# Where the expert weights and the first residual input are loaded in a fused attention and mixture-of-experts block

**Profile.** One profiled execution on the slowest core, in us unless ns is written; L12 is line 12 of the kernel. 1 busy time (PEld: TensorE's weight loads), 2 busy tenths in 40 slices (PEclk: granted clock), 3 DMA queues, 4 the chain that ended last, 5 costly groups with the idle time before them and its releaser, 6 DMA issues.

```text
span 1206.1 us, 18310 instructions
## 1 busy us (share of the span) xinstructions
PE 1102.0 (91%) x6056; PEld 529.5 (44%) x6080; DVE 896.4 (74%) x1095; ACT 712.2 (59%) x828; POOL 165.5 (14%) x153
## 2 busy tenths in 40 slices
PE   5499989998999999999988998999999899999986
PEld 4146433743335543333643743374333464333342
DVE  3176688769987689888677668865988757988856
ACT  4344568337884477886435346824788446788711
POOL 4220121102001011001013012020200101100000
PEclk9699999999999999999999999999999999999989
DMA  9911530064001550001153154016300135000000
GB/s 214 235 55 34 120 93 2 36 141 105 1 1 36 118 129 1 2 1 36 34 134 94 39 126 106 2 36 141 105 2 1 36 81 131 1 1 2 2 1 36
DMA packets 65678, 74.37 MB, mean 62 GB/s; under 512 B 14224, under 2 KB 48016, under 8 KB 65552
## 3 DMA queue, kind: packets, MB, share of 16 engines
q1 hardware_dynamic: 49968, 58.74, 19.2%
q0 software_dynamic: 13584, 11.54, 6.1%
q10 hardware_dynamic: 2000, 2.51, 0.7%
HBM read 25.58 MB, written 8.39 MB: 28 GB/s over the span
## 4 chain that ended last, share of the span: by engine, by line
PE 58%; DVE 25%; issue 8%; ACT 2%; POOL 2%; SPq 2%; DVEq 1%; DMA 1%; ACTq 0%; POOLq 0%
DVE psum_k L743 14%; PE sc L1053 13%; PE bank L1075 11%; PE sc L943 10%; PE sc L1192 7%; PE bank L943 7%; PE sc L1207 2%; DVE stats L819 2%; PE sc L1093 2%; DVE res L816 2%; SPq L364 2%; ACT prob L577 2%; PE bank L1093 2%; PE sc L1138 1%; POOL prob L467 1%
## 5 line engine op out<-in xcount | busy, mean ns | idle before, releaser
L577 ACT ACTIVATE prob<-sc 128x1024 f32<-128x1024 f32 x544 | 525.2, 1026 | 156.7 <-PE sc L1053 142.8
L743 DVE TENSOR_TENSOR psum_k<-psum_k,prob 128x2048 f32<-128x2048 f32 x170 | 395.6, 2327 | 5.1
L1053 PE MATMUL sc<-q_st,k_st 128*128 128x512 f32 x1088 | 334.3, 428 | 32.2 <-DMA q_st<-q_lo 16.3
L1053 PEld LDWEIGHTS sc<-q_st,k_st 128*128 128x128 f32 x1088 | 186.5, 191 | 279.8 <-ACT prob L577 180.2
L1075 PE MATMUL bank<-prob,v_sb 128*32 128x512 f32 x2176 | 289.1, 607 | 0.8 <-DVE ctxn L802 0.8
L467 POOL TENSOR_SCALAR_AFFINE_SELECT prob<-prob 128x1024 f32<-128x1024 f32 x64 | 88.0, 1419 | 605.6 <-ACT prob L577 605.5
L1192 PE MATMUL sc<-prob,w_sb 128*128 128x512 bf16 x488 | 117.9, 381 | 5.3 <-DVE prob L892 2.9
L743 DVE TENSOR_TENSOR psum_k<-prob 128x2048 f32<-128x2048 f32 x28 | 64.1, 2288 | 52.8 <-ACT prob L577 43.9
L1075 PEld LDWEIGHTS bank<-prob,v_sb 128*32 128x32 f32 x2176 | 43.8, 108 | 106.8 <-issue 89.9
L943 PE MATMUL bank<-q_st,wq_hi 128*128 128x512 f32 x240 | 81.0, 402 | 0.0
L609 ACT ACTIVATE prob<-sc 128x512 f32<-128x512 f32 x64 | 37.3, 597 | 68.1 <-PE sc L1192 68.0
(11 more groups left out here) (127 smaller groups left out, 998.6 us busy)
## 6 DMA issues: line engine op xcount, KB each, us to landing
q_st<-q_hi SPq DMA_DIRECT2D x128, 128.0 KB, 2.8
q_st<-q_lo SPq DMA_DIRECT2D x128, 128.0 KB, 2.8
res<-in_x SPq DMA_DIRECT2D x8, 1024.0 KB, 5.2
res<-ob_sb POOLq DMA_DIRECT2D x8, 1024.0 KB, 10.1
out_x<-res SPq DMA_DIRECT2D x32, 256.0 KB, 5.6
res<-in_xT SPq DMA_DIRECT2D x7, 1024.0 KB, 5.0
w_sb<-in_w POOLq DMA_DIRECT2D x8, 256.0 KB, 14.3
prob<-in_wqkvT ACTq DMA_DIRECT2D x4, 288.0 KB, 5.9
```

Of the source, the lines that this page charges most:

```text
L577: nc.scalar.activation(prob[t % NP][:, half * HW:(half + 1) * HW], score_half(q // TB, 2 * t + half).rearrange("p m n -> p (m n)"), ACT.Ex ...
L743: nc.vector.tensor_tensor(acc[:, :], first[:, :], prob[t % NP][:, :], ALU.add).then_inc(add_v, 1)
L1053: last = nc.tensor.matmul(dst, k_st[:, k * P:(k + 1) * P], q_st[slot][:, c * HJ:(c + 1) * HJ, at:at + P], start=True, stop=not shift)
```

**Starting point.**

- median of 3 runs: 1208.55 us (1206.21 to 1215.7)
- profiled execution: 1208.3 us, span 1206.1 us, mean granted clock 0.973
- TensorE, VectorE, ScalarE, GpSimd busy: 91%, 74%, 59%, 14% of the span
- TensorE waits for `q_st<-q_lo` DMAs in the first 170 us: 16.3 us in 6 waits
- DMAs of `stack_queries`, all blocks: x128 and x128, 128 KB each, median 2.8 us from issue to landing
- `res<-in_x`, all blocks: x8, 1024 KB each, median 5.2 us from issue to landing
- GpSimd masks of the third query tile: from 54.47 and from 58.60 us, 1.1 us each
- DMA moved, from 14 to 24, 38 to 44 and 50 to 60 us: 277, 247 and 238 GB/s

**Task.**

```python
def reference(x, Wqkv_w, Wqkv_b, out_w, out_b, router_w, w1, w2, w3):
    # x: (2, 2048, 512)
    x = layernorm(x + attention(x, Wqkv_w, Wqkv_b, out_w, out_b))
    return layernorm(x + moe(x, router_w, w1, w2, w3))

def attention(x, ...):
    qkv = einsum('bsd,ed->bse', x, Wqkv_w) + Wqkv_b     # 16 q heads, one k, one v
    scores = where(causal, einsum('bqhd,bkd->bhqk', q, k) / sqrt(32), min_val)
    return einsum('bsd,ed->bse', einsum('bhqk,bkd->bqhd', softmax(scores), v), out_w) + out_b

def moe(x, ...):
    top_scores, selected = top_k(x @ router_w.T, 2)      # 8 experts, FF = 128
    h = silu(xb @ w1b) * (xb @ w3b)                      # bf16, per expert
    return sum over the two of softmax(top_scores) * (h @ w2b)
```

**Patch.** GpSimd no longer issues the expert weights before the loop. It issues `w1` (four DMAs) behind the first query tile's masks of the first sequence, `w3` (four) behind the second's and `w2` (one) behind the third's. `add_bias` moves from behind the first query tile's masks of every block to behind the second's, ahead of `w3` in the first block; it waits there for the residual input. SyncE issues the first residual input behind the 32 DMAs of the first `stack_queries`, not ahead of them.

```diff
-            sp.wait_ge(first_low, 2 * DC)
+            stack_queries(0, 0)
             load_x(0, 0)
-            stack_queries(0, 0)
...
-            pool.wait_ge(first_in[DC - 1], 2 * 16)
-
-            for dst, src in ((w1_sb, w1), (w3_sb, w3)):
-                for c in range(DC):
-                    pool.dma_start(dst[:, :, c, :], src[:, c * P:(c + 1) * P, :].rearrange("e p f -> p e f")).then_inc(experts_in, 16)
-            pool.dma_start(w2_sb[:, :, :], w2.rearrange("e f d -> f e d")).then_inc(experts_in, 16)
...
+                def load_experts(part):
+
+                    with pool.If(b < B - 1):
+                        if part < 2:
+                            dst, src = ((w1_sb, w1), (w3_sb, w3))[part]
+                            for c in range(DC):
+                                pool.dma_start(dst[:, :, c, :], src[:, c * P:(c + 1) * P, :]
+                                               .rearrange("e p f -> p e f")).then_inc(experts_in, 16)
+                        else:
+                            pool.dma_start(w2_sb[:, :, :], w2.rearrange("e f d -> f e d")).then_inc(experts_in, 16)
...
                         if q == TB * g and g:
                             make_rstd(2 * g)
-                        if q == TB * g:
+                        if q == TB * g + 1:
                             add_bias(g)
+                        if q < 3:
+                            load_experts(q)
```

**Effect.** Change in run time: -0.43%.

The changed kernel takes 1204.03 us (median of 16 runs, 1200.93 to 1217.33) against 1211.43 us of the kernel before, timed beside it (16 runs, 1206.21 to 1220.69). The ratio is 0.9957, with a 95% interval from 0.9936 to 0.9978: 5.2 us faster, between 2.7 and 7.8 (the two medians by themselves lie 7.4 us apart). The profiled execution has a span of 1199.3 us at a mean granted clock of 0.978 (before 1206.1 us at 0.973).

What follows compares the result with a forecast made beforehand. It took the first 80 us as bound by the stacked-query DMAs TensorE waits for: 3.5 us gained on the scores less a new 0.7 us wait, about 3 us less, 1205.5 us, with a range of 1201.5 to 1210.

Steps and rivals of the forecast that it cites:

- later blocks and the second sequence see nothing: Everything after the first 80 us or so of the 1206 us span: the change was to have no effect there.
- Scores for the third tile 3.5 us earlier: First block: with the experts' DMA share gone during the first half of stacking, the scores gain about 3.5 us from 56.87.
- the 32 issues end 2.4 us earlier: First stacking on SyncE: 32 issues at about 0.64 us each from 28.52 end at 49.0 us instead of 51.4.
- the last one land 2.8 us after that: First stacking: at 2.8 us to land, the second half would be in at 51.8 us, 5 us earlier than 56.87.
- 1.5 us for w1's packets: First stacking's second half: w1, issued at about 44 to 48 us, meets its tail; 1.5 us estimated for that.
- GpSimd stops for the residual input until 57 to 58 us: add_bias, first block: GpSimd waits for the residual input, issued at 49 us and 8.1 us in flight when contended.
- a new wait of 0.7 us: First block: third tile's masks end at about 65 us; their product, otherwise starting at 64.3 us, waits about 0.7 us.
- The experts land in time for the routing: First block: the expert weights land long before route needs them at about 110 us.

**Why the prediction was right in its number and wrong in its reasons.**

**The main cause.** The whole change was forecast at 3 us less and brought 5.2 (2.7 to 7.8), inside the range given. The main cause is one that the forecast had not priced: the DMA that adds the output bias is issued one query tile later. The kernel before with this DMA moved alone ran at 0.9967 (0.9941 to 0.9993) of its time, and with it moved in the first block of each sequence alone at 0.9946 (0.9916 to 0.9975); with it moved in the other blocks alone it ran at 0.9989 (0.9955 to 1.0024). The expert loads and the order on SyncE aren't needed for the gain. What the expert loads would bring with the bias in its old place wasn't tried, and the order on SyncE alone left it open (0.9975, 0.9947 to 1.0002).

**How it works, first sequence.** The bias DMA adds 1 MB to the residual input through the same 16 DMA engines that carry the stacked queries (32 DMAs that SyncE issues, whose second half the third query tile's scores wait for). Issued behind the first tile's masks it goes out some 22 us after the first stacked DMA, while the last of the 32 are being issued; one tile later, with nothing else changed, it goes out 1 to 2 us later. That was enough for its data to meet few or none of the last queries. Counted from the first stacked DMA's issue, with the MB that GpSimd's queue moved from 43.2 us on until the third tile's scores had ended their wait:

| the bias DMA, kernel | bias issued | MB | scores start | output projection starts |
|---|---|---|---|---|
| old place: before, first profile | 22.1 | 0.42 | 28.4 | 53.0 |
| old place: before, second profile | 22.2 | 1.05 | 34.3 | 58.8 |
| old place in the first block, moved in the others | 21.9 | 1.05 | 32.8 | 57.0 |
| old place, masks held back | 22.0 | 0.82 | 30.7 | 55.6 |
| old place, residual input behind the queries | 29.7 | 0 | 25.3 | 55.7 |
| moved in all blocks, nothing else | 23.9 | 0 | 27.7 | 52.4 |
| moved in the first block, nothing else | 23.0 | 0.25 | 27.4 | 52.8 |
| the changed kernel | 32.1 | 0.85 (w1) | 28.2 | 54.7 |
| the changed kernel, residual input ahead of the queries | 22.1 | 0.95 (w1, perhaps bias) | 28.4 | 52.5 |
| bias and experts behind the fourth tile's masks | 38.7 | 0 | 23.8 | 53.2 |

In the old place, with the other loads and the masks as before, the output projection starts 53.0 to 58.8 us behind the first stacked DMA, 56.3 on average of three launches, and 52.4 to 52.8 with the bias alone moved. Each row is one launch. The Trainium skill, "DMA: Bandwidth & Descriptors", section "Queues, rings and completion order", says that each DMA engine takes turns between its queues, a packet at a time. By that, GpSimd's queue takes a share from SyncE's as long as both have work. The trace agrees: the more of the bias had gone by, the later the scores started (28.4, 30.7, 32.8 and 34.3 us for 0.42 to 1.05 MB), and the last stacked DMA landed 6.0 and 8.8 us after its issue in the two profiles of before, against 4.1 and 3.8 us with the bias moved. A start that is late for another reason also lets more of the bias go by, so it is the kernels with the DMA moved that show the cause, and not these MB.

**Where the change gives some of this back.** The changed kernel's projection starts at 54.7 us on this count, 2 us later than with the bias alone moved: w1's loads meet the last queries, and GpSimd stops for the residual input. That makes its own gain here about 56.3 - 54.7 = 1.6 us, an estimate from four launches, of which the three with the bias in its old place differ by up to 5.8 us.

**How it works, turn of the sequences.** The forecast said that later blocks and the second sequence see nothing; that step failed. At the turn GpSimd issued the bias DMA between the masks of the first and the second tile, while VectorE normalised the last block. VectorE's four operations took 8.6 us before and 3.5 us after, and TensorE waited for VectorE. From the second sequence's first scores to its first output projection it took 30.6 and 30.2 us in the two profiles of before, and 29.2 us in the changed kernel (29.0 to 29.3 in all kernels where TensorE didn't wait there). Between these profiles that is about 1.2 us. It isn't lost every time: with the masks held back it took 30.2 us, but 29.2 and 29.3 us in two other kernels with the bias in its old place at the turn, where VectorE's four operations took 6.6 and 7.5 us and TensorE didn't wait for them. Over these five launches the mean is 29.9 us, so the turn brings some 0.7 to 1.2 us. The slow operation, 5.64 us, starts at 631.48 us, just behind the bias's issue at 631.23, and ends as GpSimd's masks end. The Trainium skill, "GPSIMD Engine Reference", section "1. Specifications", says that the two engines share interfaces to the on-chip memory, and contend in some forms of VectorE's instructions. The trace agrees that the two overlap and that one slows, here and in the kernel with bias and experts behind the fourth tile's masks, where GpSimd's subtraction stretched a VectorE operation from 0.68 to 5.02 us; which part of the 5.64 us is the issue and which the masks wasn't tried.

**What goes with the clock, and what stays open.** 1.6 and 0.7 to 1.2 us are 2.3 to 2.8 of the measured 5.2. Each launch's time is recorded with its mean granted clock. Through the 75 launches of before that were timed beside the experiments a straight line falls by some 1.2 us for 0.001 of clock. At the same clock, by such a line common to both kernels, the changed kernel is 3.3 us faster than before (give or take 1.2), the one with the bias alone moved 4.1 (1.3), the one with it moved in the first block alone 3.4 (1.4), and the one with the masks held back 0.3 slower (1.4). The bracketed numbers are half of a 95% interval, and the changed kernel's 16 launches were timed at another time than these 75. The estimate agrees with what the stages show. The order on SyncE alone and the bias moved in the other blocks alone come out 1.6 and 1.7 us faster (1.3 each), so small gains there, which their ratios don't show, aren't excluded.

The rest goes with a higher clock in the changed kernel's launches, 0.974 on average against 0.971. In every profile with the bias in the old place in the first block the clock was at half during the first output projection (in the two of before and the one with the masks held back also at the first one of the second sequence), and in the changed kernel's at neither; there the twelve products of the first one took 4.61 us and 3.05 us, so such a fall costs some 1.5 us. But with the bias alone moved the clock fell at the first one too, and the mean was 0.973. How many falls the moved DMA saves, and how many are the launch's luck, these runs don't separate. A later start by itself isn't what makes falls rare: with the masks held back and all loads in place the falls came as in the kernel before, and it took 1210.73 us, ratio 1.0004 (0.9973 to 1.0034).

**The terms of the forecast, one by one.**

- *Scores for the third tile 3.5 us earlier, since the experts no longer contend: failed in the profiles compared.* They started at 56.51 us, 0.4 us earlier than 56.87. The first half did gain: its last wait ended 13.5 us behind the first stacked DMA's issue and not 19.0. For the second half the forecast had the 32 issues end 2.4 us earlier and the last one land 2.8 us after that, plus 1.5 us for w1's packets. The last issue ended at 50.35 us against 51.40, about 1 us earlier, and the wait ended 6.2 us after that, not 4.3. The median stacked DMA did land in 2.8 us, but the last ones are what counts, and w1's packets met them. With bias and experts out of the way the scores started at 52.30 us, 4.2 us before the changed kernel's, so w1's loads cost about that, where 1.5 us had been allowed. The comparison was also made with the milder of the two profiles of before, and the bias DMA, in flight in the same stretch, was not counted among what contends.
- *GpSimd stops for the residual input until 57 to 58 us, a new wait of 0.7 us: right in kind, too small.* The input, issued at 50.4 us and not 49, took 9.4 us, not 8.1; bias and w3 went out from 60.4 us, in 4.9 us where 4.55 had been taken, the masks ended at 67.5 us instead of 65, and the chain ran through them. The output projection started 1.5 us later than in the profile of before.
- *The experts land in time for the routing: held.* The table load that marks the end of the first block started at 118.84 us against 118.94.
- *Later blocks and the second sequence see nothing: failed.* The output's stores landed in 2.0 us instead of 5.6, which cost or brought nothing that could be measured; the turn of the sequences brought some 0.7 to 1.2 us.

The number came out by luck: a gain that was overrated (the queries) stood in for one that wasn't seen (the bias DMA). And the 1205.5 us were counted from 1208.55, a median of three launches; over 16 launches the kernel before took 1211.43 us, from which 3 us less is 1208.4, still inside the range.

**What to carry to other kernels.**

When a diff moves a line on the side of its purpose, price that line first: here a DMA that moved by one tile carried the gain, and the loads that the change was made for carried none that could be shown. The same DMA of 1 MB from another queue cost nothing measurable beside the output's stores, and several us beside the last pieces of a transfer that TensorE waited for. A stretch in which queues contend differs by several microseconds between launches (28.4 to 34.3 us here), so one profile of it isn't the kernel.

**What the runs showed of the hardware.**

- The same 32 stacked DMAs, with the same bias DMA issued beside the last of them, let the scores start 28.4, 32.8 and 34.3 us after their first issue in three launches; with neither bias nor expert loads beside them it took 23.8 us, of which the 32 issues fill 21.6 us of SyncE's time.
- How far a 1 MB DMA of GpSimd's gets beside another queue varies: 0.25, 0.42 and all of its 1.05 MB had gone by when those scores started, in three launches that issued it 22 to 23 us behind the first stacked DMA.
- A VectorE operation of 0.68 us took 5.02 us beside GpSimd's subtraction on 128x2048 elements, which took 4.92 us.
- The stores of 256 KB land in 5.6 us with the bias DMA beside them and in 2.0 us without, and this alone, in six of seven blocks, moved the time by nothing that could be measured (0.9989, 0.9955 to 1.0024).
